# Attention operand stacks laid out by dimension and term, with part of the causal mask in their spare rows

## The diff under test

In a half of 64 rows, the row of dimension d and term t was 8 t + d and is now 8 d + t. One DMA writes the 16 rows (both halves) of a term, every eighth partition, where two DMAs wrote 8 rows each. Each dimension has eight rows for six terms, so two are spare: row 8 d + 6 and row 8 d + 7. The maxima sit in the spare rows of dimension 7 (rows 62 and 63). In the spare rows of dimensions 0 to 3, one for each block of 128 tokens, Q holds -1e30 for the first half of the block and K holds 1 for the second half, so the score matmul itself masks that quadrant. What is left of the mask are two triangles of 64 columns, and one matmul writes them for both heads of a two-head unit or tile. The spare rows are built by GpSimd and copied to all pairs by DMAs of 128 KB: four for each stack at the start, and one for K with each later stack. The maxima matmul reads 62 rows instead of 48, the tile matmul 64 instead of 50. The second stack's Q loads wait for the maxima of group 0, its K loads for those of group 1.

```diff
...
 Q_PARTS = (0, 0, 0, 1, 1, 2)
 K_PARTS = (0, 1, 2, 0, 1, 0)
 HALF = P // 2
-MAX_ROW = len(Q_PARTS) * HEAD_DIM
-ROWS = MAX_ROW + 2
+TERM_STEP = 8
+SPARE = len(Q_PARTS)
+MAX_ROW = HALF - 2
+ROWS = HALF
...
 PAIR_HALF = PAIRS // 2
-STACK_DMAS = 2 * len(Q_PARTS)
-STACK_DONE = 16 * STACK_DMAS
-def loads_of(t, part):
+STACK_DONE = 16 * len(Q_PARTS)
+KEYS_DONE = STACK_DONE + 16
+def terms_of(t, part):
     of = Q_PARTS if t == "q" else K_PARTS
-    return [(term, half) for term in range(len(of)) if of[term] == part for half in range(2)]
+    return [term for term in range(len(of)) if of[term] == part]
+def keys_done(number):
+    return STACK_DONE * (number % 2) + KEYS_DONE * ((number - 1) // 2 + (1 - number % 2))
+SPARE_MADE = 10
 LATE_LOADS = 16 * (BLOCKS + 4)
...
         above, below = sb("above", [P, 3 * HALF], BF16), sb("below", [P, 3 * HALF], BF16)
         mask_qk, mask_kq = sb("mask_qk", [P, P], BF16), sb("mask_kq", [P, P], BF16)
         pick = sb("pick", [P, 3 * HALF], BF16)
-        minus_ones = sb("minus_ones", [2, TOKENS], BF16)
+        spare_q, spare_k = sb("spare_q", [2 * HEAD_DIM, TOKENS], BF16), sb("spare_k", [2 * HEAD_DIM, TOKENS], BF16)
+        spare_none, minus_ones = (sb(n, [2 * HEAD_DIM, TOKENS], BF16) for n in ("spare_none", "minus_ones"))
         minus_half = sb("minus_half", [P, BLOCKS])
         one = sb("one", [1, 1])
...
         def first_rows(t, h, part):
-            for term, half in loads_of(t, part):
-                to, first = HALF * half + term * HEAD_DIM, HALF * half + HALF // 2 * h
-                yield ((q_stack if t == "q" else k_stack)[0][to:to + HEAD_DIM, PAIR_HALF * h:PAIR_HALF * (h + 1), :],
-                       parts[(t, 0)][first:first + HALF // 2, part, :])
+            for term in terms_of(t, part):
+                yield ((q_stack if t == "q" else k_stack)[0][term:P:TERM_STEP, PAIR_HALF * h:PAIR_HALF * (h + 1), :],
+                       parts[(t, 0)][HALF * h:HALF * (h + 1), part, :])
+        def to_pairs(rows):
+            return rows[:].rearrange("p (o q) -> p o q", o=1).to_broadcast([2 * HEAD_DIM, PAIRS, TOKENS])
         def prob_at(l, kb, j):
...
             load_x(x_normed[1], 1, x_normed_loaded[1])
             load_x(x_added, 0, x_added_loaded)
-            sp.wait_ge(minus_made, 1)
-            for n in range(2):
-                for a in range(2):
-                    rows = k_stack[n][HALF * a + MAX_ROW:HALF * a + ROWS, :, :]
-                    src = minus_ones[:].rearrange("p (o q) -> p o q", o=1).to_broadcast([2, PAIRS, TOKENS])
-                    sp.dma_start(rows, src).then_inc(minus_loaded[n], 16)
+            def load_spare(n):
+                for stack, rows in ((q_stack[n], (spare_q, spare_none)), (k_stack[n], (spare_k, minus_ones))):
+                    for k in range(2):
+                        sp.dma_start(stack[SPARE + k:P:TERM_STEP, :, :], to_pairs(rows[k])).then_inc(spare_loaded[n], 16)
             sp.sem_inc(stored, 16)
+            sp.wait_ge(spare_made, SPARE_MADE)
+            load_spare(0)
             def load_first_q(h, part):
                 if h == 0 and part == 0:
...
                     sp.wait_ge(middle_ready[(l, "q")], run - 1 if chain == "q" else run + 1)
                 else:
                     sp.wait_ge(low_ready[(l, "q")], run + 1)
-                for term, half in loads_of("q", part):
-                    first = HALF * half + term * HEAD_DIM
-                    sp.dma_start(q_stack[n][first:first + HEAD_DIM, :, :],
-                                 parts[("q", n)][HALF * half:HALF * half + HALF, part, :]).then_inc(q_loaded[n], 16)
+                for term in terms_of("q", part):
+                    sp.dma_start(q_stack[n][term:P:TERM_STEP, :, :], parts[("q", n)][:, part, :]).then_inc(q_loaded[n], 16)
             def load_late(slot):
...
             for h in range(2):
                 for part in range(3):
                     load_first_q(h, part)
+            load_spare(1)
             for w, c in enumerate((wq_c, wk_c, wv_c, wo_c)):
                 twice = circ_ap[w:w + 1, :].rearrange("o (r n) -> o r n", r=2)
                 for r in range(2):
...
                 pool.tensor_copy(mask_kq[rows, :], below[rows, cols]).then_inc(consts_ready, 1)
                 pool.wait_ge(consts_ready, 5 + 2 * a)
+            for tile in (spare_q, spare_none, minus_ones):
+                pool.memset(tile[:], 0.0).then_inc(spare_made, 1)
+            pool.wait_ge(spare_made, 3)
+            def blocks_of(tile, half):
+                return tile[:].rearrange("p (b h q) -> p b h q", b=BLOCKS, h=2)[:, :, half, :]
+            for a in range(2):
+                pool.affine_select(out=minus_ones[:], in_=minus_ones[:], pattern=[[0, TOKENS]], compare_op=ALU.not_equal,
+                                   fill=-1.0, base=-(HEAD_DIM * a + HEAD_DIM - 1), channel_multiplier=1).then_inc(spare_made, 1)
+                pool.affine_select(out=blocks_of(spare_q, 0), in_=blocks_of(spare_q, 0), pattern=[[-1, BLOCKS], [0, HALF]],
+                                   compare_op=ALU.not_equal, fill=MASKED, base=-HEAD_DIM * a, channel_multiplier=1
+                                   ).then_inc(spare_made, 1)
+                pool.wait_ge(spare_made, 5 + 2 * a)
+            pool.tensor_copy(spare_k[:], minus_ones[:]).then_inc(spare_made, 1)
+            pool.wait_ge(spare_made, 8)
+            for a in range(2):
+                pool.affine_select(out=blocks_of(spare_k, 1), in_=blocks_of(spare_k, 1), pattern=[[-1, BLOCKS], [0, HALF]],
+                                   compare_op=ALU.not_equal, fill=1.0, base=-HEAD_DIM * a, channel_multiplier=1
+                                   ).then_inc(spare_made, 1)
+                pool.wait_ge(spare_made, 9 + a)
             def normalise(k, x, run, turn):
                 pool.wait_ge(rstd_ready[k], run + 1)
...
             def load(t, number, part):
                 n = number % 2
                 stack, loaded = (q_stack if t == "q" else k_stack)[n], second_q_loaded if t == "q" else k_loaded[n]
-                for term, half in loads_of(t, part):
-                    first = HALF * half + term * HEAD_DIM
-                    pool.dma_start(stack[first:first + HEAD_DIM, :, :],
-                                   parts[(t, n)][HALF * half:HALF * half + HALF, part, :]).then_inc(loaded, 16)
+                for term in terms_of(t, part):
+                    pool.dma_start(stack[term:P:TERM_STEP, :, :], parts[(t, n)][:, part, :]).then_inc(loaded, 16)
             def load_stack(chain, t, part, run):
                 number = LOADS.index((chain, run))
...
                     return
                 if number == 1:
                     if part == 0:
+                        pool.wait_ge(max_loaded["qk".index(t)], 32)
                         pool.wait_ge(first_high[t], 2)
                     elif part == 1:
                         pool.wait_ge(act_read, ACT_AT[("q", t, 1)] + 1)
...
                         pool.wait_ge(low_ready[(0, t)], 2)
                 elif t == "k" and part == 0:
                     pool.wait_ge(act_full, last_tile((number - 1) * PHASE_SLOTS - 1) + 1)
+                    pool.dma_start(k_stack[number % 2][SPARE:P:TERM_STEP, :, :],
+                                   to_pairs(spare_k if chain == "q" else minus_ones)).then_inc(k_loaded[number % 2], 16)
                 load(t, number, part)
             def split(chain, t, run):
...
                 group, kb = divmod(slot, BLOCKS)
                 j = tiles_of(slot)[t][k]
                 if kb == 0 and t == 0 and k == 0:
-                    if slot % PHASE_SLOTS == 0 and slot < 2 * PHASE_SLOTS:
-                        pe.wait_ge(minus_loaded[n], 16 * 2)
                     pe.wait_ge(max_loaded[group % 2], 32 * (group // 2 + 1))
                 if k == 0:
                     open_act(("E", slot, t))
...
                 pair, lo = pair_of(group, j // 2), HALF * (j % 2)
                 return pe.matmul(bank_of(("E", slot, t))[:, k * width:(k + 1) * width],
                                  k_stack[n][lo:lo + ROWS, pair, kb * P:(kb + 1) * P],
-                                 q_stack[n][lo:lo + ROWS, pair, first:TOKENS], start=True, stop=(l == 1))
+                                 q_stack[n][lo:lo + ROWS, pair, first:TOKENS], start=(k == 0), stop=(l == 1),
+                                 skip_group_check=True)
             def score_unit(slot, u, k):
                 l, n, group = layer_of(slot), stack_of(slot), slot // BLOCKS
                 qb, js = units_of(slot)[u]
+                if slot % PHASE_SLOTS == 0 and slot < 2 * PHASE_SLOTS and u == 0 and k == 0:
+                    pe.wait_ge(spare_loaded[n], 16 * 4)
                 if slot in (0, PHASE_SLOTS // 2) and u == 0 and k == 0:
                     for t in "qk":
                         pe.wait_ge(first_loaded[(t, slot // (PHASE_SLOTS // 2))], STACK_DONE)
                 elif slot % PHASE_SLOTS == 0 and u == 0 and k == 0:
```

(57 more changed lines are left out.)

## The computation

```python
# block 0: latent attention, causal (4 batches)
attn = jnp.einsum('bhql,bkl->bhqk', q_lat, c_kv) / sqrt(hs)
causal = jnp.tril(jnp.ones((T, T), dtype=bool))
attn = jnp.where(causal[None, None], attn, -jnp.inf)
attn = jax.nn.softmax(attn, axis=-1)
...
x = x + attention0(layernorm(x))
x = x + int4_linear(layernorm(x)) + bias + low_rank(...)
# block 1: circulant q, k, v; attention without a mask
attn_logits = jnp.einsum('bqhd,bkhd->bhqk', Q, K) * scale
attn_weights = jax.nn.softmax(attn_logits, axis=-1)
...
x = x + circulant(out_merge, wo_c, wo_b)
x = x + spiking_ffn(layernorm(x))
```

## Where the time went without the edit

| | before |
|---|---|
| median of 3 runs | 507.95 us (506.64 to 508.94) |
| the profiled execution's own time | 505.88 us |
| its span | 504.1 us |
| TensorE matmul busy | 416.2 us, 83%, 3624 instructions |
| VectorE busy | 362.0 us, 72% |
| ScalarE busy | 292.5 us, 58% |
| GpSimd busy | 199.4 us, 40% |
| chain that ended last | TensorE 51%, VectorE 27%, ScalarE 7%, DMA 4%, GpSimd 4% |

### Profiler output for the unedited kernel

One profiled execution on the slowest core, in us unless ns is written; L12 is line 12 of the kernel. 1 busy time (PEld: TensorE's weight loads), 2 busy tenths in 40 slices (PEclk: granted clock), 3 DMA queues, 4 the chain that ended last, 5 costly groups with the idle time before them and its releaser, 6 DMA issues.

```text
span 504.1 us, 9627 instructions
## 1 busy us (share of the span) xinstructions
PE 416.2 (83%) x3624; PEld 175.3 (35%) x3624; DVE 362.0 (72%) x782; ACT 292.5 (58%) x614; POOL 199.4 (40%) x269
## 2 busy tenths in 40 slices
PE   5554989898978898999898899889998899988461
PEld 3221545445534331234445242222323122232230
DVE  6453686688667989966744889998985989662252
ACT  3401566656845677787564457768687556866110
POOL 5694021843475374027522483226421402033031
PEclk9955699999989999999888699999999889999595
DMA  3278011341063005203220024200410000000000
GB/s 92 70 112 114 12 27 41 77 72 27 3 100 50 3 19 91 42 2 64 35 33 2 1 56 61 33 3 14 83 28 5 2 23 2 1 2 21 0 1 21
DMA packets 22555, 18.22 MB, mean 36 GB/s; under 512 B 6874, under 2 KB 20652, under 8 KB 22508
## 3 DMA queue, kind: packets, MB, share of 16 engines
q1 hardware_dynamic: 17132, 10.48, 11.4%
q0 software_dynamic: 5376, 7.11, 8.1%
HBM read 3.59 MB, written 1.05 MB: 9 GB/s over the span
## 4 chain that ended last, share of the span: by engine, by line
PE 51%; DVE 27%; ACT 7%; DMA 4%; POOL 4%; issue 3%; SPq 1%; POOLq 0%; DVEq 0%; ACTq 0%
DVE row_max L1000 19%; PE heads_bank L905 14%; PE bank_dve L841 10%; PE bank_act L819 5%; ACT probs L1207 4%; PE bank_act L749 3%; PE bank_act L785 3%; DMA q_stack<-max_rows 3%; PE bank_dve L718 3%; PE bank_dve L860 2%; PE bank_act L713 2%; PE bank_act L771 2%; PE bank_dve L888 2%; POOL k_stack L687 1%; PE bank_act L860 1%
## 5 line engine op out<-in xcount | busy, mean ns | idle before, releaser
L1000 DVE TENSOR_REDUCE row_max<-bank_dve 128x1 f32<-128x512 f32 (+2 forms) x448 | 267.7, 646 | 73.2 <-PE bank_dve L860 47.3
L1207 ACT ACTIVATE probs<-bank_act 128x512 f32<-128x512 f32 (+1 forms) x448 | 225.2, 575 | 106.2 <-PE bank_act L860 61.8
L841 PE MATMUL bank_dve<-k_stack,q_stack 48*128 48x512 bf16 (+3 forms) x512 | 158.9, 364 | 30.7 <-DVE row_max L1000 17.9
L819 PE MATMUL bank_act<-q_stack,k_stack 50*128 50x512 bf16 (+3 forms) x512 | 137.8, 357 | 11.7 <-DMA q_stack<-max_rows 10.3
L905 PE MATMUL heads_bank<-probs,v_ones 128*18 128x512 f32 (+3 forms) x1024 | 121.4, 545 | 0.2 <-ACT probs L1207 0.2
L841 PEld LDWEIGHTS bank_dve<-k_stack,q_stack 48*128 48x128 bf16 x512 | 44.5, 96 | 170.2 <-DVE row_max L1000 132.0
L860 PE MATMUL bank_act<-mask_kq,pick 64*128 64x128 bf16 (+1 forms) x512 | 54.1, 211 | 0.0
L860 PE MATMUL bank_dve<-mask_qk,pick 64*128 64x64 bf16 (+1 forms) x512 | 53.9, 217 | 0.0
L819 PEld LDWEIGHTS bank_act<-q_stack,k_stack 50*128 50x128 bf16 x512 | 38.0, 95 | 30.5 <-issue 10.8
L593 POOL DMA_DIRECT2D k_stack<-parts_k x84 | 47.1, 568 | 1.9 <-POOL parts_k L626 1.9
L860 PEld LDWEIGHTS bank_act<-mask_kq,pick 64*128 64x128 bf16 x512 | 40.8, 99 | 8.2 <-issue 2.7
(11 more groups left out here) (190 smaller groups left out, 442.0 us busy)
## 6 DMA issues: line engine op xcount, KB each, us to landing
k_stack<-parts_k POOLq DMA_DIRECT2D x84, 64.0 KB, 3.6
q_stack<-parts_q SPq DMA_DIRECT2D x72, 64.0 KB
x_normed<-in_L_attn_x_dram SPq DMA_DIRECT2D x4, 256.0 KB, 3.2
x_added<-in_L_attn_x_dram SPq DMA_DIRECT2D x4, 256.0 KB, 4.8
q_stack<-max_rows SPq DMA_DIRECT2D x64, 4.0 KB
out_dram<-result SPq DMA_DIRECT2D x4, 256.0 KB, 2.3
q_stack<-parts_q SPq DMA_DIRECT2D x24, 32.0 KB
k_stack<-parts_k POOLq DMA_DIRECT2D x24, 32.0 KB, 3.3
```

What stands on the lines that cost most here:

```text
L819: return pe.matmul(bank_of(("E", slot, t))[:, k * width:(k + 1) * width], k_stack[n][lo:lo + ROWS, pair, kb * P:(kb + 1) * P], q_stack[n][ ...
L841: return pe.matmul(bank_of(("M", slot, u))[:, k * width:(k + 1) * width], q_stack[n][lo:lo + MAX_ROW, pair, qb * P:(qb + 1) * P], k_stack[ ...
L1000: dve.tensor_reduce(to, scores, AX_X, ALU.max).then_inc(dve_read, 1)
L1207: act.activation(probs[slot % P_RING][:, begin:begin + len(js) * width], act_bank(use)[:, 0:len(js) * width], ACT.Exp).then_inc(act_read, 1)
```

## Timing with the edit

The edit saved 5.3% of the run time.

The changed kernel took 480.25 us (477.56 to 485.25, 4 runs) beside 507.62 us before: a ratio of 0.9467, 95% interval 0.9423 to 0.9511, so 27.4 us less. The forecast was 495 us, range 486 to 504: the direction was right, the gain twice as large as forecast. One of the four runs (485.25 us) was disturbed and is not in the ratio.

What follows compares the result with a forecast made beforehand. The prediction took loading to bound the start and TensorE the layers' masked attention. From 507.95 us it subtracted 5 us for the first maxima and 8 us for the masks, giving 495 us, range 486 to 504.

Steps and rivals of the forecast that it cites:

- "cancel": Start: about 3.4 us of saved K issues against 5 to 6 us of new GpSimd operations and spare-row copies; first scores unmoved.
- The first maxima, 8.00 us to about 3, gain 5 us: Start: row maxima go out before the second stack's loads, so their 8.00 us transfer becomes about 3; gain 5 us.
- The masks, 8 us: Layers' masked attention: 1024 mask matmuls become 768, masked columns per head 192 to 128; the chain returns about 8 us.
- The 18 us of TensorE time: Masked attention: 256 fewer mask matmuls at 0.07 us of real TensorE time each, 18 us.
- "half as many transfers": Start: the first half of the K stack needs 6 issues instead of 12, about 3.4 us of issue saved.

## Review

### Why the prediction was wrong in size

The changed kernel is 27.4 us faster (ratio 0.9467, 0.9423 to 0.9511). The prediction's sum had two terms, 5 us at the start and 8 us for the lighter masks, 13 us in all. The main cause of the gain is the loading of the operand stacks: their transfers no longer stand in front of the small transfers of row maxima that the next tiles wait for. That ended a wait of 8.00 us at the start. With nothing but the late load of the second stack put into the kernel before, this wait was 1.81 us, and the kernel was 6.7 us ahead once the maxima of the second group were copied. And it shortened a wait of 4.38 us in mid-run to 2.27; with the rows of a term put back on neighbouring partitions it was 4.22. By the trace the start without the masks' share (7.2 us) and the stretch with the mid-run wait (4.5 us) hold 11.7 of the 27.1 us of span, and 4.4 us more, behind the last store, go with the halved number of K transfers.

The 27.1 us of span are placed below by the times at which each kernel copies the maxima of its 32 groups of heads, counted from 0. Point by point:

- **The start up to the first maxima: "cancel", gain 0.** Too low. The saved issues, set against the added preparation of spare rows, came out 2.9 us ahead, 1.0 of them by the lighter masks (with the old masks put back it was 1.9). GpSimd's ten new operations took 5.5 us, as estimated (5 to 6).
- **The first maxima, 8.00 us to about 3, gain 5 us.** Right, in mechanism and nearly in size. From the first maxima to the second the kernel gained 6.5 us, and 1.2 of these come from the masks. Without the late load 3.9 of them were lost. But the late load alone is not enough: in the kernel before it gave back 2.9 of 6.7 us, because the maxima of the third group then waited 4.26 us behind K's late load. In the kernel after they wait 2.37; with as few transfers but neighbouring rows 2.47, and with twice as many but spread rows 2.74. So either half of the new layout removes that wait. The halved number of Q transfers is needed for another reason, for SyncE issues in order: with all transfers halved in size and doubled in number it had 24 Q issues instead of 12, and the first maxima went out at 43.57 us instead of 37.28, though they were copied only 1.4 us later. That kernel took 491.34 us and was 6.6 us behind by the second maxima.
- **The masks, 8 us.** The number was met in part by luck. With the 1024 mask matmuls put back the kernel took 486.72 us (ratio 0.9634), about 8 us more, but the trace of that run shows only about 4 us spread over the masked slots. 2.1 us came from one VectorE subtraction that took 2.11 instead of 0.17 us beside GpSimd's work, and 1.9 us from a stretch with a clock of 0.86 instead of 0.93. The 18 us of TensorE time from which the term was worked out aren't the masks' either: TensorE is 18.1 us less busy, but only 10.0 of them come back with the old masks, and only 5.2 by comparison with a kernel that has the new masks and the same mean clock, 0.924. VectorE's busy time stayed, and most masked groups of the kernel after are only 0.2 us shorter.
- **The step that failed: the sum put at nothing what lies outside the start and the masks.** It took "half as many transfers" as fewer issues at the start only, and the time of a copy as given, and had no term for the wait of 4.38 us in mid-run. The DMA engines spent 92 us of engine time per MB before and 69 after, on GpSimd's queue. With 12 transfers of 8 rows, every eighth partition, it was 68; with 6 transfers of 16 neighbouring rows 83. So for this rate the place of the rows decides, not number or size. The stretch with the mid-run wait gained 4.5 us, and neighbouring rows cost 3.5 of them. About 2 of the 3.5 are the wait itself; the rest went along with a lower granted clock in that stretch, 0.86 instead of 1.00.
- **Also put at nothing: the end.** From the issue of the last store to the end of the span it was 8.2 us before and 3.8 after, 4.4 us of the gain. Nothing of the computation is left there. It was 3.8 to 3.9 us in all runs with one K transfer for each term, and 7.8 to 8.3 us in all with two; with K alone doubled in number it was 8.3, and that kernel took 485.49 us. So it goes with the number of transfers in GpSimd's program. What is done in that time wasn't found.
- **The clock.** In five stretches (from group 18 to 19, 20 to 21, 22 to 23, 28 to 29, 29 to 30) both the time and the granted clock differed between the two profiles, by 1.00 against 0.88 in the clearest, and together they make 4.0 us of the 27.1. From 18 to 19, 22 to 23 and 28 to 29 the low clock came and went between kernels with the same work there, so these 1.4 us can't be put down to the change. From 20 to 21 and 29 to 30 (2.5 us) it was 0.88 to 0.89 in both kernels with the old layout and 1.00 in the kernel after and the five made from it. That may belong to the change; no run shows why. Part of the margin of each experiment is of this kind.

Sum by the trace: start 9.4 (2.2 of them by the masks), mid-run 4.5, the end 4.4, clock 4.0, and about 1.0 for a VectorE subtraction of 1.17 us before (0.17 after) while GpSimd issued K loads. That is 23.3 of 27.1 us. The other 3.8 lie in small steps, about 2 of which come back with the old masks. So beside the forecast of 13 us the start without its share of the masks gave 7.2 us instead of 5, the masks gave about 4 instead of 8, and the rest of the gain had no term: mid-run 4.5, the end 4.4, clock 4.0, the subtraction 1.0, and almost 2 us that aren't placed. In timed runs the largest single loss, about 13 us (491.34 us), came with twice as many transfers; neighbouring rows cost about 7 (486.57 us) and loading the second stack early about 11 (490.36 us), each with some low-clock stretches in it, so they can't be added.

The Trainium skill ("SBUF — State Buffer", Door 1: the DMA port swizzle) says that DMA bandwidth depends on how many of 16 SBUF ports the partitions reach, four neighbouring partitions sharing one. By its table 8 neighbouring rows reach 2 ports, 16 neighbouring rows 4, and the 16 spread rows 8. The measured order, 92, 83 and 69 us per MB, agrees with it. By the same table 8 spread rows, as in the kernel with half transfers, reach 4 ports, as many as 16 neighbouring ones, and yet they took 68 us per MB and not 83. So the ports of a single transfer don't account for all of it; whether the transfers of the other half, under way at the same time, make up for it, no run here shows. The Trainium skill also ("DMA: Bandwidth & Descriptors", Why a DMA increments its semaphore by 16 and not by 1) has a transfer of 8 rows use 8 engines and one of 16 rows all 16. That would make number and size the cause; here 8 spread rows took 68 us per MB and kept the mid-run stretch at 8.69 us, so in this kernel, with several transfers under way at once, it made no difference that these runs show.

### What to carry to other kernels

When a small transfer that the next step needs shares the DMA engines or the issuing queue with bulk loads, look at what stands before it in both places: let the bulk load wait until the small one has landed, and count the issues that precede it on its own queue. Cutting the number of bulk transfers and spreading the partitions that they write help in different places: the first where the issuing queue is what is waited for (6.6 us at this kernel's start), the second where the DMA engines are (3.5 us in mid-run). Check the rate per engine rather than the bytes. An engine's saved busy time is not the time saved: the named times of the mask matmuls fell by 24.6 us, from 108.0 to 83.4, and that was worth about 4 us.

### What was not expected of the hardware

- Copies between SBUF tiles cost 92 us of engine time per MB into 8 neighbouring partitions, 83 into 16 neighbouring ones and 68 to 69 into every eighth, by 8 or by 16 rows.
- Issuing a transfer got slower when the DMA engines were full (share 1.02): 0.96 to 2.27 us each on SyncE with the second stack loaded early, 0.59 to 1.09 us for the same four transfers in the kernel after (share 0.60).
- Twice as many K transfers in GpSimd's program made the time after the last store 4.4 us longer (8.3 instead of 3.8 us).
- A VectorE subtraction of two small SBUF tiles (16 columns, 0.17 us) took 1.17 and 2.11 us where GpSimd was issuing transfers and adding SBUF tiles.
